# A two-layer graph kernel: the matrix that places edge weights is made by one VectorE instruction per chunk, from a pattern in PSUM

## The diff under test

The equality with the relative destination and the multiplication by the three parts of the weight, two instructions per group, become one instruction for each of the four chunks; its pattern (0 to 41, three times) is copied once into PSUM bank 5. The relative destinations are kept as f32. The folds use bank 4 alone. The sum with the residual (layer 1) and with the bias (layer 2) is written back into the projection's PSUM bank and read from there, so that the next projection into it waits for the tile's last read.

```diff
-        relT = sb("relT", [P, CHUNKS + AHEAD * GC], bf16)
+        relT = sb("relT", [P, CHUNKS + AHEAD * GC], f32)
...
+        places = ps[:, 5, 0:3 * WIN].rearrange("p (a j) -> p a j", a=3)
...
-                act.activation(ht[:, b, :], xt[:, b, :], ACT.Relu, bias=shift[:, b, 0:1], scale=rstd[:, b, 0:1])
-                act.activation(pair[:, b, 0:D], xt[:, b, :], ACT.Relu, bias=shift[:, b, 0:1],
+                act.activation(ht[:, b, :], ps[:, bank, :], ACT.Relu, bias=shift[:, b, 0:1], scale=rstd[:, b, 0:1])
+                act.activation(pair[:, b, 0:D], ps[:, bank, :], ACT.Relu, bias=shift[:, b, 0:1],
...
+            def bank_free(l, t):
+                if l == 0:
+                    pe.wait_ge(s_pair, START + t - 1)
+                else:
+                    pe.wait_ge(s_pair, START + TILES)
+                    pe.wait_ge(s_out, START + t - 1)
...
-                pe.wait_ge(s_x1, START + n - 1)
+                bank_free(l, n - l * TILES)
...
-                        pe.wait_ge(s_add, START + g - 1)
+                        pe.wait_ge(s_add, START + g)
...
-                            last = nc.tensor.matmul(ps[:, 4 + q % 2, k * WIN:(k + 1) * WIN],
+                            last = nc.tensor.matmul(ps[:, 4, k * WIN:(k + 1) * WIN],
...
-                    nc.vector.tensor_tensor(xt[:, buf, :], xt[:, buf, :], ps[:, 6 + b, :], ALU.add).then_inc(s_x1, 1)
+                    nc.vector.tensor_tensor(ps[:, 6 + b, :], xt[:, buf, :], ps[:, 6 + b, :], ALU.add).then_inc(s_x1, 1)
...
-                    nc.vector.bn_stats(stats[:, buf, 0, :], xt[:, buf, :]).then_inc(s_bn, 1)
+                    nc.vector.bn_stats(stats[:, buf, 0, :], ps[:, 6 + b, :]).then_inc(s_bn, 1)
...
-                                                   in1=xt[:, buf, :], op0=ALU.mult, op1=ALU.add).then_inc(s_pair, 1)
+                                                   in1=ps[:, 6 + b, :], op0=ALU.mult, op1=ALU.add).then_inc(s_pair, 1)
...
-                    nc.vector.tensor_tensor(ht[:, buf, :], ps[:, 6 + b, :], bias_t, ALU.add).then_inc(s_x1, 1)
+                    nc.vector.tensor_tensor(ps[:, 6 + b, :], ps[:, 6 + b, :], bias_t, ALU.add).then_inc(s_x1, 1)
...
-                    nc.vector.scalar_tensor_tensor(out=out_t[:, buf, :], in0=ht[:, buf, :], scalar=0.0,
+                    nc.vector.scalar_tensor_tensor(out=out_t[:, buf, :], in0=ps[:, 6 + b, :], scalar=0.0,
...
-                nc.vector.tensor_tensor(hot[:, q % 2], iota_w[:, :].unsqueeze(1).to_broadcast([P, GC, WIN]),
-                                        relT[:, bass.ds(c, GC)].unsqueeze(2).to_broadcast([P, GC, WIN]),
-                                        ALU.is_equal).then_inc(s_hot, 1)
-                dve.wait_ge(s_hot, g + 1)
                 dve.wait_ge(s_sum, START + g + 1 - GB)
-                nc.vector.tensor_tensor(
-                    hot3[:, q, :, 0:3 * WIN].rearrange("p c (a j) -> p c a j", a=3),
-                    hot[:, q % 2].unsqueeze(2).to_broadcast([P, GC, 3, WIN]),
-                    w3[:, bass.ds(c, GC), :].unsqueeze(3).to_broadcast([P, GC, 3, WIN]),
-                    ALU.mult).then_inc(s_hot3, 1)
+                for k in range(GC):
+                    last = nc.vector.scalar_tensor_tensor(
+                        out=hot3[:, q, k, 0:3 * WIN].rearrange("p (a j) -> p a j", a=3), in0=places,
+                        scalar=relT[:, bass.ds(c + k, 1)],
+                        in1=w3[:, bass.ds(c + k, 1), :].rearrange("p c a -> p (c a)").unsqueeze(2).to_broadcast(
+                            [P, 3, WIN]), op0=ALU.is_equal, op1=ALU.mult)
+                last.then_inc(s_hot3, 1)
...
+                nc.vector.tensor_copy(places, iota_w[:, :].unsqueeze(1).to_broadcast([P, 3, WIN])).then_inc(s_places, 1)
```

More of the change, by code:

```diff
@@ L120, in gnn_kernel @@
         hot3 = part(4 * GC * P // 2).bitcast(bf16).rearrange("p (b c m) -> p b c m", b=4, c=GC)
-        hot = part(2 * GC * WIN // 2).bitcast(bf16).rearrange("p (b c j) -> p b c j", b=2, c=GC)
         xt = part(3 * D).rearrange("p (b d) -> p b d", b=3)
@@ L188, in gnn_kernel @@
         s_rows = [sem(f"rows_gathered{b}") for b in range(GB)]
-        s_hot = sem("onehot_made")
+        s_places = sem("places_copied")
         s_hot3 = sem("weights_in_place")
@@ L307, in store_second @@
                 n0, n = whole(t)
-                sp.wait_ge(s_out, t + 1)
+                sp.wait_ge(s_out, START + t + 1)
                 sp.dma_start(node_rows(out, t), out_t[0:n, b, :]).then_inc(s_ost[b], 16)
@@ L577, in std_tile, with relu_tile @@
                                scale=1.0 / SCALE ** 2).then_inc(s_std, 1)
-            def relu_tile(n, b, stored):
+            def relu_tile(n, b, stored, bank=None):
+                bank = 6 + (b if bank is None else bank)
                 act.wait_ge(s_shift, n + 1)
@@ L628, in _ @@
                         std_tile(n + 2, 2)
-                        relu_tile(n + 2, 2, None)
+                        relu_tile(n + 2, 2, None, 0)
                         clear(TILES - 4, 4)
@@ L647, in gen_tile @@
                             std_tile(n, buf)
-                            relu_tile(n, buf, stored)
+                            relu_tile(n, buf, stored, b)
                     act.wait_ge(g_sc, 16 * CHUNKS * (l + 1))
@@ L741, in _ @@
                         pe.wait_ge(s_add, START + (l + 1) * GROUPS)
-                        pe.wait_ge(s_x1, START + l * TILES + t - 1)
+                        bank_free(l, t)
                         product(l, t % 2, lambda k: aggT[:, k, t * P:(t + 1) * P])
@@ L882, in _ @@
             dve.sem_inc(s_pair, START)
+            dve.sem_inc(s_out, START)
             def finish_first(n, b, buf, loaded, step):
@@ L950, in _ @@
                 dve.wait_ge(s_zero, STEPS - XB)
+                nc.vector.tensor_copy(places, iota_w[:, :].unsqueeze(1).to_broadcast([P, 3, WIN])).then_inc(s_places, 1)
+                dve.wait_ge(s_places, 1)
                 for k in range(AHEAD):
@@ L958, in add_in @@
                         cols = aggT[:, :, bass.ds(base, WIN)]
-                        nc.vector.tensor_tensor(cols, cols, ps[:, 4 + q % 2, 0:KD * WIN].rearrange(
+                        nc.vector.tensor_tensor(cols, cols, ps[:, 4, 0:KD * WIN].rearrange(
                             "p (k j) -> p k j", k=KD), ALU.add).then_inc(s_add, 1)
```

## The program it belongs to

```python
h = relu(layernorm(x))
x = x + segment_sum((h @ W0)[src] * edge_weight[:, None], dst)      # layer 1
h = relu(layernorm(x))
x = x + relu(segment_sum((h @ W1)[src] * edge_weight[:, None], dst) + b)   # layer 2
```

## The kernel as it stood

| | before |
|---|---|
| median time of 3 runs | 2295.85 us (2293.68 to 2299.18) |
| span of the profiled execution | 2298.1 us |
| busy PE / DVE / ACT / POOL | 1712.9 / 814.5 / 469.6 / 1701.0 us |
| chain that ended last | PE 31%, POOL 26%, issue 21%, DMA 16%, DVE 4% |
| remainder's subtraction, line 904 | 33.9 us, 49 times |
| mean granted TensorE clock | 0.872 of full speed |

### Profiler output for the unedited kernel

How to read it: one execution, slowest core, us unless ns; L and a number is a source line. 1 busy time by engine, 2 the same in 40 slices (tenths; PEclk the granted TensorE clock), 3 DMA queues, 4 the chain that set the end, 5 groups by cost and what they waited for, 6 DMA issues and landing times.

```text
span 2298.1 us, 27933 instructions
## 1 busy us (share of the span) xinstructions
PE 1712.9 (75%) x7465; PEld 968.0 (42%) x7465; DVE 814.5 (35%) x2020; ACT 469.6 (20%) x810; POOL 1701.0 (74%) x1727
## 2 busy tenths in 40 slices
PE   1177877887788777887766778877888888777787
PEld 0044444444444444444433444444444445444443
DVE  8522334433433344334442232333332333323332
ACT  7411122222221222122221111111111111111111
POOL 6677777777777777777737777777777777777774
PEclk9977899888987899888986787999887888889999
DMA  8877778777777777777757777777777777777775
GB/s 306 272 206 204 231 243 244 233 234 239 237 233 243 242 244 233 241 241 241 241 164 217 204 224 222 233 231 232 223 229 233 233 229 225 224 232 232 232 230 164
DMA packets 185265, 529.82 MB, mean 231 GB/s; under 512 B 31354, under 2 KB 33844, under 8 KB 185242
## 3 DMA queue, kind: packets, MB, share of 16 engines
q0 software_dynamic: 133120, 436.31, 65.3%
q1 hardware_dynamic: 52122, 93.25, 11.4%
HBM read 478.24 MB, written 51.20 MB: 230 GB/s over the span
## 4 chain that ended last, share of the span: by engine, by line
PE 31%; POOL 26%; issue 21%; DMA 16%; DVE 4%; ACT 1%; DVEq 1%; SPq 1%; POOLq 0%; ACTq 0%
POOL rows L451 26%; PE ps L704 17%; DMA rows<-h_dram,idx_now 15%; PE ps L686 8%; PE ps L715 5%; DMA scratch<-in_x_dram 1%; DVE stats L790 1%; DVE scratch L808 1%; DVE scratch L934 0%; DVEq L974 0%; DVE scratch L939 0%; DMA h_dram<-scratch 0%; ACT wmat L504 0%; ACT scratch L602 0%; DVE stats L891 0%
## 5 line engine op out<-in xcount | busy, mean ns | idle before, releaser
L451 POOL DMA_INDIRECT rows<-h_dram,idx_now x1664 | 1641.9, 987 | 544.2 <-issue 504.4
L704 PE MATMUL ps<-rows,scratch 128*128 128x512 f16 x3328 | 969.3, 444 | 511.9 <-DMA rows<-h_dram,idx_now 466.5
L704 PEld LDWEIGHTS ps<-rows,scratch 128*128 128x128 bf16 x3328 | 346.5, 112 | 1014.7 <-issue 716.2
L602 ACT ACTIVATE scratch<-ps 128x512 f32<-128x512 f32 x416 | 246.7, 593 | 1474.7 <-PE ps L704 1474.6
L715 PEld LDWEIGHTS ps<-fold,scratch 128*128 128x128 f32 x3328 | 483.8, 211 | 84.9 <-issue 26.6
L715 PE MATMUL ps<-fold,scratch 128*128 128x42 f32 x3328 | 450.6, 290 | 10.2 <-ACT scratch L602 10.2
L939 DVE TENSOR_TENSOR scratch<-scratch,w 128x504 bf16<-128x504 bf16 x419 | 287.2, 685 | 468.3 <-PE ps L704 406.0
L686 PE MATMUL ps<-wmat,scratch 128*128 128x512 f32 x752 | 383.1, 656 | 0.3 <-ACT scratch L566 0.3
L686 PEld LDWEIGHTS ps<-wmat,scratch 128*128 128x128 f32 x752 | 150.6, 211 | 158.2 <-issue 157.8
L889 DVE TENSOR_TENSOR scratch<-scratch,ps 128x512 f32<-128x512 f32 x49 | 33.7, 688 | 465.8 <-PE ps L686 465.8
L959 DVE TENSOR_TENSOR aggT<-aggT,ps 128x168 f32 x416 | 135.6, 326 | 120.2 <-PE ps L715 113.1
(11 more groups left out here) (68 smaller groups left out, 290.8 us busy)
## 6 DMA issues: line engine op xcount, KB each, us to landing
rows<-h_dram,idx_now POOLq DMA_INDIRECT x1664, 3.7
scratch<-in_x_dram SPq DMA_DIRECT2D x24, 512.0 KB, 5.0
h_dram<-scratch SPq DMA_DIRECT2D x24, 512.0 KB, 3.7
scratch<-in_x_dram SPq DMA_DIRECT2D x48, 256.0 KB, 4.4
h_dram<-scratch SPq DMA_DIRECT2D x48, 256.0 KB, 3.4
y_dram<-scratch SPq DMA_DIRECT2D x48, 256.0 KB, 4.6
scratch<-y_dram SPq DMA_DIRECT2D x48, 256.0 KB, 5.0
out_dram<-scratch SPq DMA_DIRECT2D x48, 256.0 KB, 3.6
```

The source lines that it names most:

```text
L451: pool.indirect_dma_start(out=rows[:, k, :], out_offset=None, in_=h_dram[l][:, :], in_offset=bass.IndirectOffsetOnAxis(ap=idx_now[:, m, k: ...
L602: act.activation(agg[:, q % 2, :], ps[:, q, :], ACT.Copy).then_inc(s_evac, 1)
L704: last = nc.tensor.matmul(ps[:, q, :], hot3[:, q, c, :], rows[:, q * GC + c, part_ * D:(part_ + 1) * D], start=(c == 0 and part_ == 0), st ...
```

## Expected

The prediction took GpSimd, issuing 1664 gathers one by one, to bound the kernel. About 62 of 68 us of gather delay would go: 2295.9 - 62 = 2234 us, stated as 2236, range 2224 to 2266.

## On the chip

The edit saved 2.3% of the run time.

| | before | after |
|---|---|---|
| median time | 2296.06 us (2293.68 to 2299.18, 4 runs) | 2246.1 us (2244.36 to 2248.74, 4 runs) |
| ratio, 95% interval | | 0.9772 (0.9754 to 0.979) |
| span of the profiled execution | 2298.1 us | 2242.8 us |
| busy DVE | 814.5 us | 868.6 us |
| all gathers, busy | 1641.9 us | 1582.2 us |

The account below looks back on a forecast made before the run.

Parts of the forecast that it names:

- a loss of 62 us: GpSimd's gathers: about 62 of 68 us of delay go, all on the path, since VectorE's operations read PSUM.
- The cause: Gathers on GpSimd: a start waits for the end of a VectorE operation with both tensors in SBUF, not one reading PSUM.
- The term: Delay of the 1664 gathers: 1641.9 us against 1574 at 946 ns each, 68 us, of which some 5 stay.
- The step that failed: VectorE's added work, one copy and perhaps 0.1 us per group, lies off the path, beside 5 us per four gathers.
- The way to slower: One fold bank: TensorE waits some 1.5 us per group for VectorE's addition, gathers wait for rows, about 2440 us; slower 0.04.

## Review

### Why the prediction was right, and what it missed

It forecast 2236 us (2224 to 2266) from a loss of 62 us; 2246.1 us and 50 us were measured.

**The cause.** It said that GpSimd's issue of gathers bounds the kernel, and that a gather's start waits while VectorE works on two tensors in SBUF, but not while one of them is in PSUM. That is the cause of the measured gain, shown from both sides. With the two old VectorE instructions kept and only their operands moved to PSUM (and the folds in one bank), the mean gather fell from 987 to 954 ns and the kernel took 2252.14 us against 2293.91 of the old kernel beside it. With the fused instructions kept and only their pattern moved back to SBUF, it took 2262.97 us. And an operation of 0.68 us added to each group cost the gathers 29.0 us in SBUF (1610.7 against 1581.7 us), beside a twin of the same length that read PSUM. Fusing as such is not what gained: the first of these kernels fuses nothing and has most of the gain, and VectorE is busier after the change (868.6 us against 814.5).

**The size.** It took the delay as 1641.9 us less 1664 gathers at 946 ns, 68 us, and let 5 us of it stay, so that 62 go. The gathers lost 59.7 us. The term was good to 2 us, but its two parts were less good, and their errors cancelled in part: against the median of 949 ns, the same before and after, the delay was 62.8 us and not 68, and 3.1 us of it stayed and not 5. Nor did the delay follow VectorE's busy time. In the trace before, the gathers that begin in a multiplication (287.2 us busy) lose 40.2 us together, those in the three residual operations on two SBUF tensors (101 us) 22.1, and those in a comparison (138.1 us) only 1.5. The change takes two of these three residual operations to PSUM as well, so the sum holds all the same. That it rests on a difference of measured times, and not on a model of how often a gather meets an operation, is why: such a model, tried on the operation added in SBUF, forecast 54 us where 29 were measured.

**The step that failed.** It put all that the change adds off the path, and gave the single fold bank no cost in its sum. In the passes (the stretches in which gather follows gather) this holds: VectorE's new work (54 us, 0.13 per group) and TensorE's new waits for the fold bank (125.1 us) left the gathers' idle time nearly as it was (544.2 to 547.1 us). At the end of each layer no gather is left to hide behind. There the second of two folds now waits for VectorE's addition, 0.7 us, and the projection behind it took 8.83 us in layer 1 and 8.60 in layer 2 instead of 7.13; the first part of the last one ran at a granted clock of 0.56 instead of 1.00. The turn between the layers and the end together grew by 4.4 us. With the bank alone changed in the old kernel the time moved by less than its interval (ratio 1.0006, 0.9988 to 1.0024), so this is shown in the traces and not in the time.

**The rest.** The first stretch lost 1.1 us, the gathers' passes 58.6, the turn and the end gave back 4.4: 55.3 us between the profiled executions. The remaining 5 us between that and the 50 of the medians lie in which executions were profiled, a long one before and the shortest after.

**The way to slower.** It named the single fold bank: TensorE would wait some 1.5 us per group, hold up the gathers and bring the kernel to 2440 us; four groups of buffers spoke against it. The wait was 0.3 us per group (125.1 us over 416), and the buffers did absorb it: with the bank alone changed, TensorE's wait for rows shrank by 97 us while its wait for additions grew by 128, and the gathers' idle time did not move.

### What to carry to other kernels

If GpSimd's indirect DMAs set the pace, look at their mean against their median: the difference, times their number, is what something else takes from them, and the timeline names it. Put one operand of VectorE's frequent operations into PSUM, even a constant, and even if VectorE gets busier, as long as it has time to spare (here it was busy for 39% of the span). Where that can't be done, short instructions look better than long ones: four of two SBUF tensors, 1.12 us together, cost the gathers 24 us over the kernel, one of 0.68 us per group 29. To cut one operation into several of the same work wasn't tried. A new wait that vanishes inside a pass can come out again at its ends (4.4 us here), where there is nothing left to overlap with.

### What the runs showed of the hardware

- The hold is mostly per instruction. Four instructions of two SBUF tensors in a row, 1.12 us together, made one gather late by 0.03 and another by 0.12 us, and 367 of 372 by no more than 0.20; a single one of 0.68 us that began 0.15 us before a gather made it last 1.35 us, 0.40 more than an undisturbed one.
- An operand that VectorE reads per partition as a scalar, and one bf16 tensor broadcast from SBUF, do not hold a gather as long as the other tensor is in PSUM: 951 ns on average.
- A gather loses less than the whole overlap. Where VectorE's operation ended 0.53 us after the gather's start (1509.44 + 0.68 against 1509.59), the gather lost 0.40. In the kernel before, 251 gathers begin within a multiplication; 243 of them are late by what is left of it less 0.13 us, or not at all where less is left, to within 0.015 us. The other eight begin in its first 0.04 us and are not late. So an operation of 0.33 us, the comparison, cost next to nothing: 1.5 us for the 47 gathers that begin in one.
- A gather that has begun does not hold VectorE: the 277 multiplications of the kernel before that began within 0.9 us after a gather's start took 685 ns on average, as all 419 did.
- TensorE's granted clock fell to 0.56 in a projection that follows two short folds with 0.61 and 0.52 us of idle time; 10 of 12 projections in such places took 8.60 to 8.83 us instead of 7.13.
